# Gated linear attention with turned products, the root mean square behind the output projection, and value rows that wait head by head

### What does this kernel compute?

```python
def _rmsnorm(x, w, eps=1e-06):
    return x * jax.lax.rsqrt(jnp.mean(x * x, axis=-1, keepdims=True) + eps) * w

q = jax.nn.silu(x @ Wq.T)
f = jax.nn.sigmoid(x @ Wk.T)
log_f = jax.nn.log_sigmoid(f)
k = 1.0 - f
v = x @ Wv.T
...
# 4 heads of 128; per token: S = exp(g) * S + k v^T, o = q S
out = _gla_scan(split_heads(q), split_heads(k), split_heads(v), split_heads(log_f))
out = out.reshape(b, n, D)
out = _rmsnorm(out, norm_w)
return out @ Wo.T
...
x = x + _L1_attn_ref(_layernorm(x, axis=-1), ...)
x = x + _L1_ffn_ref(_layernorm(x, axis=-1), ...)
```

### Which lines change?

The value rows wait for one query head more per tile instead of for all four before the first. The product of scores and values comes out transposed (channels on partitions), so that the 16 transposes go. VectorE applies the norm weight while it moves it out of PSUM. ScalarE squares the unweighted product, and TensorE sums the squares over the channels by products with a column of ones. The reciprocal root multiplies the row behind the output projection, in the instruction that adds it to x. On all three engines the work of the four tiles is interleaved. Two buffers have new places in memory.

```diff
-        g_at = kb(112, B, 512)
-        g_o = kb(120, B, D)
+        g_at = kb(40, B, 512)
+        g_sq = kb(32, B, GH, S)
# ScalarE
-            for t in range(B):
-                act.wait_ge(go_ready, t + 1)
-                nc.scalar.activation(g_o[:, t, :], ps[:, 4 + t, :], ACT.Square, accum_out=ssq[:, t:t + 1])\
-                    .then_inc(sq_done, 1)
-            act.wait_ge(sq_done, B)
-            nc.scalar.activation(std[:, :], ssq[:, :], ACT.Sqrt, bias=eps[:, 1:2], scale=1.0 / D).then_inc(rms_ready, 1)
-            for k in range(KC):
-                act.wait_ge(goT_psum, k + 1)
-                nc.scalar.activation(g_oT[:, k, :], ps[:, k, :], ACT.Copy, scale=norm_w[:, k:k + 1]).then_inc(goT_ready, 1)
-
+            def square(t):
+                act.wait_ge(goT_ready, t + 1)
+                nc.scalar.activation(g_sq[:, t, :, :], ps[:, 4 + t, :].rearrange("p (h s) -> p h s", s=S), ACT.Square)\
                     .then_inc(sq_done, 1)
+            def rms_root(t):
+                act.wait_ge(ssq_ready, t + 1)
+                nc.scalar.activation(ssq[:, t:t + 1], ps[:, 2, t:t + 1], ACT.Sqrt, bias=eps[:, 1:2], scale=1.0 / D)\
+                    .then_inc(rms_ready, 1)
+            square(0)
+            square(1)
+            rms_root(0)
+            square(2)
+            rms_root(1)
             root(6, 0)
-            for t in range(1, B):
-                xnT_copy(5, t - 1)
-                root(6, t)
-                lead_x(5, t - 1, x1_hi)
+            xnT_copy(5, 0)
+            square(3)
+            rms_root(2)
+            root(6, 1)
+            lead_x(5, 0, x1_hi)
+            xnT_copy(5, 1)
+            rms_root(3)
+            root(6, 2)
+            lead_x(5, 1, x1_hi)
+            xnT_copy(5, 2)
+            root(6, 3)
+            lead_x(5, 2, x1_hi)
             xnT_copy(5, B - 1)
# VectorE (mask_at(t) is the loop body of before)
-            dve.wait_ge(rms_ready, 1)
-            link(nc.vector.reciprocal(rstd[:, :], std[:, :]))
-            for t in range(B):
-                nc.vector.tensor_scalar(g_o[:, t, :], ps[:, 4 + t, :], rstd[:, t:t + 1], None, ALU.mult).then_inc(go_done, 1)
-            for t in range(B):
-                add_row(t, gout_ready, 4 + t)
+            def weigh_oT(t):
+                dve.wait_ge(go_ready, t + 1)
+                nc.vector.tensor_tensor(g_oT[:, :, S * t:S * t + S], ps[:, 4 + t, :].rearrange("p (h s) -> p h s", s=S),
+                                        norm_w[:, :].unsqueeze(2).to_broadcast([P, GH, S]), ALU.mult).then_inc(goT_ready, 1)
+            def gout_added(t):
+                dve.wait_ge(rms_ready, t + 1)
+                link(nc.vector.reciprocal(rrow[:, t:t + 1], ssq[:, t:t + 1]))
+                dve.wait_ge(gout_ready, t + 1)
+                nc.vector.scalar_tensor_tensor(out=x[:, t, :], in0=ps[:, 4 + t, :], scalar=rrow[:, t:t + 1], in1=x[:, t, :],
+                                               op0=ALU.mult, op1=ALU.add).then_inc(x_added, 1)
                 dve.wait_ge(x_added, 4 * B + t + 1)
                 spread(6, t, x)
-                normalise(6, t)
+            mask_at(0)
+            mask_at(1)
+            weigh_oT(0)
+            mask_at(2)
+            weigh_oT(1)
+            gout_added(0)
+            mask_at(3)
+            weigh_oT(2)
+            normalise(6, 0)
+            gout_added(1)
+            weigh_oT(3)
+            normalise(6, 1)
+            gout_added(2)
+            normalise(6, 2)
+            gout_added(3)
+            normalise(6, 3)
             xnT_last(5)
# TensorE (attend(t) is the loop body of before)
-            pe.wait_ge(gq_done, GH)
             for t in range(B):
+                pe.wait_ge(gq_done, t + 1)
                 project(xnT, lv, 0, gv_ready, t)
...
-            for t in range(B):
+            def attended(t):
                 pe.wait_ge(at_done, t + 1)
                 for h in range(GH):
-                    ins = mm(ps[:, 4 + t, P * h:P * h + P], g_at[:, t, S * h:S * h + S], g_v[:, t, P * h:P * h + P], 0, 1)
+                    ins = mm(ps[:, 4 + t, S * h:S * h + S], g_v[:, t, P * h:P * h + P], g_at[:, t, S * h:S * h + S], 0, 1)
                 ins.then_inc(go_ready, 1)
-            pe.wait_ge(go_done, B)
-            for k in range(KC):
-                for t in range(B):
-                    ins = nc.tensor.transpose(ps[:, k, S * t:S * t + S], g_o[:, t, P * k:P * k + P], ident[:, :])
-                ins.then_inc(goT_psum, 1)
-            pe.wait_ge(goT_ready, KC)
-            for t in range(B):
-                project(g_oT, lo, 4, gout_ready, t)
-                if t >= 1:
-                    turn_xn(5, t - 1)
+            def sum_squares(t):
+                pe.wait_ge(sq_done, t + 1)
+                pe.wait_ge(at_done, 3)
+                if t >= 1:
+                    pe.wait_ge(rms_ready, t)
+                for h in range(GH):
+                    ins = mm(ps[:, 2, t:t + 1], g_sq[:, t, h, :], ones[:, 0:1], h, GH)
+                ins.then_inc(ssq_ready, 1)
+            attend(0)
+            attend(1)
+            attended(0)
+            attend(2)
+            attended(1)
+            sum_squares(0)
+            project(g_oT, lo, 4, gout_ready, 0)
+            attend(3)
+            attended(2)
+            sum_squares(1)
+            project(g_oT, lo, 4, gout_ready, 1)
+            turn_xn(5, 0)
+            attended(3)
+            sum_squares(2)
+            project(g_oT, lo, 4, gout_ready, 2)
+            turn_xn(5, 1)
+            sum_squares(3)
+            project(g_oT, lo, 4, gout_ready, 3)
+            turn_xn(5, 2)
```

More of the change, by code:

```diff
@@ L326, in build @@
         at_ready, at_done, go_ready, sq_done = (sem(n) for n in ("at_ready", "at_done", "go_ready", "sq_done"))
-        rms_ready, go_done, goT_psum, goT_ready, gout_ready = (sem(n) for n in ("rms_ready", "go_done", "goT_psum", "goT_ready", "gout_ready"))
+        rms_ready, ssq_ready, goT_ready, gout_ready = (sem(n) for n in ("rms_ready", "ssq_ready", "goT_ready", "gout_ready"))
         m1_loaded = [sem(f"m1_loaded{i}") for i in range(2)]
@@ L1416, in _, with mask_at @@
                     .then_inc(qk_decayed, 1)
-            for t in range(B):
+            def mask_at(t):
                 dve.wait_ge(at_ready, t + 1)
@@ L1922, in _, with attend @@
             pe.wait_ge(ga_done, GH)
-            for t in range(B):
+            def attend(t):
                 if t >= 2:
```

### What did one profiled run look like?

One profiled execution on the slowest core, in us unless ns is written; L12 is line 12 of the kernel. 1 busy time (PEld: TensorE's weight loads), 2 busy tenths in 40 slices (PEclk: granted clock), 3 DMA queues, 4 the chain that ended last, 5 costly groups with the idle time before them and its releaser, 6 DMA issues.

```text
span 1440.0 us, 27044 instructions
## 1 busy us (share of the span) xinstructions
PE 1353.3 (94%) x10534; PEld 1083.8 (75%) x10534; DVE 803.2 (56%) x1737; ACT 664.5 (46%) x1156; POOL 392.5 (27%) x286
## 2 busy tenths in 40 slices
PE   7999999999999999999897799989879999999998
PEld 5979779797887979788544447844447789999996
DVE  3674666637675477746546664575635234444445
ACT  4373553636345363644415333422134446666663
POOL 3412123030221313123033347620016740000021
PEclk9999999999999999999999889999988999999999
DMA  6212022021220202113022121120091359999993
GB/s 232 74 34 71 31 75 83 23 74 45 64 71 17 89 31 91 43 60 129 27 102 77 58 104 59 59 100 17 7 331 29 118 177 357 369 359 352 369 363 127
DMA packets 35984, 176.30 MB, mean 122 GB/s; under 512 B 8929, under 2 KB 9105, under 8 KB 27554
## 3 DMA queue, kind: packets, MB, share of 16 engines
q1 hardware_dynamic: 32930, 166.59, 32.5%
q0 software_dynamic: 2944, 8.17, 1.6%
HBM read 160.55 MB, written 14.20 MB: 121 GB/s over the span
## 4 chain that ended last, share of the span: by engine, by line
PE 38%; DVE 7%; POOL 3%; issue 2%; ACT 2%; DMA 0%; POOLq 0%; DVEq 0%; ACTq 0%
PE ps L1561 19%; PE ps L1594 16%; DVE arena L1409 1%; PE ps L1569 1%; POOL arena L695 1%; DVE dU_lo L1518 1%; PE ps L1977 1%; DVE amax L1263 1%; DVE arena L1254 0%; POOL slot_rows L672 0%; DVE arena L1275 0%; PE ps L1796 0%; PE ps L1684 0%; POOL u_lo L632 0%; POOL x L609 0%
## 5 line engine op out<-in xcount | busy, mean ns | idle before, releaser
L538 POOL TENSOR_TENSOR c_lo<-xn,c_hi 128x1024 fp32r<-128x1024 f32 x64 | 157.1, 2457 | 484.8 <-ACT c_hi L742 484.8
L1561 PE MATMUL ps<-arena 128*128 128x128 f32 (+4 forms) x1680 | 219.5, 308 | 8.8 <-DVE arena L1254 4.1
L1561 PEld LDWEIGHTS ps<-arena 128*128 128x128 f32 (+3 forms) x1680 | 177.6, 183 | 42.9 <-issue 23.3
L1594 PE MATMUL ps<-wv_hi,c_hi 128*128 128x256 f32 x512 | 149.3, 292 | 5.5 <-issue 5.5
L1594 PE MATMUL ps<-wv_lo,c_hi 128*128 128x256 f32 x512 | 146.1, 285 | 0.0
L1594 PE MATMUL ps<-wv_hi,c_lo 128*128 128x256 f32 x512 | 146.0, 285 | 0.0
L1684 PE MATMUL ps<-ident,arena 128*128 128x128 f32 x1024 | 136.2, 279 | 7.8 <-DVE arena L1120 6.2
L1136 DVE CUSTOM_DVE_ANT_0 arena<-ps,arena,mx 128x512 f32<-128x512 f32 x192 | 135.5, 748 | 7.0 <-issue 7.0
L1684 PEld LDWEIGHTS ps<-ident,arena 128*128 128x128 f32 x1024 | 109.8, 141 | 36.4 <-DVE arena L1120 13.4
L1518 DVE TENSOR_TENSOR dU_lo<-arena,dU_hi 128x1024 fp32r<-128x1024 f32 x76 | 88.0, 1221 | 83.1 <-ACT dU_hi L992 83.1
L759 ACT ACTIVATE arena<-arena,negm 128x2048 f32<-128x2048 f32 x64 | 127.9, 1999 | 12.0 <-DVE negm L1146 12.0
(11 more groups left out here) (288 smaller groups left out, 2649.3 us busy)
## 6 DMA issues: line engine op xcount, KB each, us to landing
arena<-in_m SPq DMA_DIRECT2D x42, 2048.0 KB, 8.0
xn<-in_ctx SPq DMA_DIRECT2D x64, 512.0 KB, 3.5
arena<-in_w SPq DMA_DIRECT2D x8, 1024.0 KB, 7.0
y_rows<-arena SPq DMA_DIRECT2D x1, 7680.0 KB, 34.3
arena<-in_mask SPq DMA_DIRECT2D x4, 1024.0 KB, 4.6
y_rows<-arena SPq DMA_DIRECT2D x16, 256.0 KB, 7.5
arena<-in_wqkv SPq DMA_DIRECT2D x1, 3072.0 KB, 13.0
arena<-in_wm SPq DMA_DIRECT2D x1, 2048.0 KB, 7.4
```

What stands on the lines that cost most here:

```text
L538: nc.gpsimd.tensor_tensor(c_lo[:, n % 2, :, :], cx[n % 2], c_hi[:, n % 2, :, :].bitcast(F32), ALU.subtract)\
L1561: return nc.tensor.matmul(out, lhsT, rhs, start=(k == 0), stop=(k == n - 1))
L1594: ins = nc.tensor.matmul(out, x_(k), y_(k), start=start and k == 0 and i == 0, stop=stop and k == chunks - 1 and i == 2)
```

### What were the times without the change?

| | |
|---|---|
| time, median of 3 runs | 1443.12 us (1441.7 to 1444.92) |
| profiled execution: its own time | 1441.7 us |
| profiled execution: span | 1440.0 us |
| mean granted TensorE clock | 0.974 of full |
| busy TensorE / VectorE / ScalarE / GpSimd | 94% / 56% / 46% / 27% |

### Did it help?

Change in run time: -1.1%.

| | before | after |
|---|---|---|
| time, median | 1443.47 us (4 runs, 1441.7 to 1444.92) | 1426.88 us (4 runs, 1425.92 to 1429.57) |
| ratio after / before | | 0.9889, 95% interval 0.987 to 0.9907 |
| profiled execution: its own time, span | 1441.7, 1440.0 us | 1429.57, 1427.8 us |
| mean granted TensorE clock | 0.974 | 0.976 |

What follows compares the result with a forecast made beforehand. The prediction took TensorE, with holes, to bound the stretch where the change acts. Savings of 6.2 us (value rows) and 6.6 us (attention to last projection), 12.8 us off 1443.1, gave 1430.5 us, 8 in 10 between 1425.5 and 1436.5.

Steps and rivals of the forecast that it cites:

- Value rows wait head by head: First term, query products to attention: attention starts at about 1029.2 instead of 1035.4 us, 6.2 us saved.
- Both parts of the term: Value rows: the 4.2 us hole before them goes, and the four take 13.8 us instead of 15.7.
- the decay on VectorE does not bind: Before attention: VectorE's decay chain ends at 1026.1 us, ahead of attention's start at about 1029.2 us.
- Attention to the last add: Second term, attention to the end of the last output projection: 30.9 us instead of 37.5, 6.6 us saved.
- The sum: Same stretch: 10.6 us small instructions, 3.5 sums of squares, 13.8 projections, about 2 turned tiles, 1 waits: 30.9 us.
- three turned tiles of normalised rows: An item of the stretch from attention to the last output projection, estimated at about 2 us.
- What lies behind the last projection: After the last output projection: the work keeps its order, and no saving was counted there.
- its weight loads wait for compute: After the last projection: later weight loads are triggered by compute, so they move along with it; no size given.
- the transposes, their copies and the scaling: Between attention and the projections: 16 transposes, copies and scaling leave the path, within the 6.6 us saved.
- The slow side: Attention tiles: TensorE waits on each tile's chain, about 3.8 us each, 15 us, ending at 1445.5 us; slower had chance 0.03.

Runs made afterwards that it cites:

- all eight kernels: The kernel before, the kernel after and the six follow-up kernels that take the change apart, profiled once each; the first two measured 1443.47 and 1426.88 us.

### Why was the prediction right, and where its sum was short?

The change made the kernel 16.6 us faster (1426.88 against 1443.47 us); the forecast was 12.8 us, to 1430.5 us, in a range that held the result. The main cause is that two holes in TensorE's work closed, each with a stretch at a lower granted clock behind it: one in front of the value rows (6.2 us), and one behind the attention products, where the root mean square stood in the path (8.1 us of 8.2 in that stretch). That second hole, 5.36 us, held ScalarE's load of its table for the root (1.28 us) and VectorE's scaling of the four rows (2.73 us), with the root itself between them. With these two parts alone, the value waits and the root moved behind the projection, the kernel took 1428.99 us.

- **Value rows wait head by head: 6.2 us forecast, 6.19 measured in the trace** (query products to attention, 49.84 to 43.65 us). Both parts of the term held: the hole of 4.22 us went, and the four rows took 13.90 us instead of 15.70. With this edit alone the kernel was 5.7 us faster. That the decay on VectorE does not bind held too: it ended 3.1 us before attention started (1030.46 and 1033.59).
- **Attention to the last add: 6.6 us forecast, 8.16 measured** (37.56 to 29.40 us). This is the term that was mis-sized. The mechanism was right: TensorE has no hole left and runs at its higher level. The sum was 30.9 us where 29.4 were needed: it had three turned tiles of normalised rows (2 us) inside the stretch, where only two lie ahead of the last add, 0.44 us each; 1 us of waits, where 0.24 us came; and 3.5 us for the sums of squares, which took 3.3. Against that the four projections took 14.1 us, not 13.8, and 0.3 us passed from their end to the add; the 96 small instructions took the 10.6 us of the sum.
- **What lies behind the last projection was priced at nothing; it gained 1.5 us.** Last add to first expert product fell from 8.98 to 8.25 us, and the next stretch from 6.93 to 6.19. The first is for the most part a collision of VectorE with GpSimd, told below: the three kernels that have it took 8.98 to 9.69 us there, the five without it 8.25 to 8.32. The second is TensorE's clock at the start of the experts, where the granted mean over the first 16 to 17 us was 0.83 before and 0.88 after; over all eight kernels this stretch took 6.04 to 6.93 us and did not go with any one part of the change, so that the change caused it is not shown. The rest of the program moved along: 351.14 and 350.37 us from there on. As forecast, its weight loads wait for compute: the queue that issues them waited for TensorE 104.5 and 84.0 us in sum at two lines of its program before, and 104.4 and 84.1 us after.
- **The prediction gave the transposes, their copies and the scaling as one thing that leaves the path.** That was too coarse. With the root late but the 16 transposes kept, the stretch took 29.49 us, as good as the 29.40 of the whole change. Behind a hole the transposes cost 3.68 us, at full clock 1.97; and the one-column products that replace the row sums eat what turning saves: 3.3 us, against 3.96 us for the transposes at full clock with the waits on both sides of them.
- **The slow side, in which each tile exposes its chain of weighting, square, sum and root, did not come.** The prediction put 3.8 us on a tile and named no rows for it; the waits on TensorE came to 0.24 us for all four. Nor was it the interleaving that prevented it: with all stages in their old order the kernel took 1426.45 us.
- **The clock is about 40% of the gain in the two stretches**: 1.8 us in the value rows, 1.7 in the transposes and 2.2 in the first projections, 5.7 of 14.3. Filling both holes with products that nobody reads, with nothing else changed, made the kernel 5.6 us faster.

What stays open: the 0.8 us between the 15.8 us of the four stretches and the 16.6 us of the medians is less than the spread of single runs.

### What carries over to other kernels?

Price a hole in TensorE's work with what follows it: here the holes of 4.2 and 5.4 us cost 1.8 and 3.9 us more in the products behind them, and filling them with products that nobody reads got most of that back. A scalar per row that commutes with a product (a root mean square before a projection) belongs behind it, where nobody waits for it; do this first, and only then ask whether transposes are still worth removing. Interleave tiles only where a trace shows that the stage order leaves TensorE waiting.

### What did the runs show of the hardware?

**One output column costs nearly as much as 128.** The sums of squares (32 fp32 instructions with a one-column right side) start 0.81 us apart per eight, 0.10 us each; the mixed products of 128 and 64 columns ran at 10.62 / 96 = 0.11 us, and 32 instructions of 128 columns, with which the kernel with both holes filled covers its first one, took 3.67 us from their start to that of the next group, 0.115 us each. The form groups of the kernel after (instructions | busy us, mean ns) show the load of the 128x128 weights as long for both:

```profile
L1598 PEld LDWEIGHTS ps<-arena 128*128 128x128 f32 x96 | 13.5, 191 | 8.0 <-issue 6.2 <-ACT arena L917 1.5
L1598 PEld LDWEIGHTS ps<-ones,arena 128*128 128x128 f32 x32 | 3.9, 192 | 0.4 <-issue 0.4
```

That the load sets this pace is a reading that no run tested, and the turned tiles speak against the load's recorded length alone: their weight loads took 141 ns on average, and the four instructions of a tile still took 0.43 to 0.44 us, 0.11 us each.

**An order of 0.06 us decided over 0.9 us.** The last normalisation on VectorE took 1.49 us in the kernel before and 0.55 in the kernel after. Before, the subtraction on GpSimd started 0.06 us ahead of it (timelines of GpSimd, then of VectorE):

```profile
1075.51 1.26 POOL L579 TENSOR_TENSOR x_lo<-xnT,x_hi 128x512 fp32r<-128x512 f32 x1 [2.50 <-ACT x_hi L721]
```

```profile
1075.57 1.49 DVE L1055 TENSOR_SCALAR xn<-x,mv,rstd 128x512 f32<-128x512 f32 x1
```

In the kernel after VectorE was first, by 0.30 us, and GpSimd's took 1.38 instead of 1.26 us. The order changed because VectorE's normalisation began 2.32 us behind the last add to x, not 2.62 as before; why it did is not shown.

```profile
1065.61 1.38 POOL L579 TENSOR_TENSOR x_lo<-xnT,x_hi 128x512 fp32r<-128x512 f32 x1 [3.20 <-ACT x_hi L721]
```

```profile
1065.31 0.55 DVE L1069 TENSOR_SCALAR xn<-x,mv,rstd 128x512 f32<-128x512 f32 x1
```

Over all eight kernels, 1.49 us stands in the three where GpSimd came first by 0.05 or 0.06 us (the kernel before, the one with the value waits alone, and the one with the holes filled) and 0.55 in the five where VectorE came first. Not all of the 0.9 us reached TensorE: its last turned tile began 4.17 us behind the last add before and 3.71 us after, where TensorE's own earlier products held it and no longer the normalisation. The Trainium skill, "SBUF — State Buffer", section "SBUF: two separate sides", has VectorE, for some of its instructions, and GpSimd share one pair of ports as an exclusive lock, which whoever starts first holds for a whole instruction. The traces agree that the one that starts first decides who is slowed. They do not show a full block: GpSimd's instruction had 1.20 us left, and waiting that out would make 1.75 us of the 0.55, where 1.49 was measured.
